# Two edits to a four-layer graph and expert kernel: a narrower wait in front of the adjacency product, and the slot-table filling moved among the second stage's weight loads

## The chip, the cores and the metric

The kernel runs on one core of one Trainium2 chip. Its time is the device time of one execution in microseconds (us). A run of it is timed three times, and the median is what a change is measured by. One further execution is recorded by the hardware profiler; all rows below are from that one.

A core has five engines that run side by side, each with its own list of instructions in a fixed order: PE (TensorE: matrix products and transposes, results in PSUM), DVE (VectorE), ACT (ScalarE), POOL (GpSimd) and SP (SyncE, which here only issues transfers). An instruction can wait until a semaphore has reached a number. Everything behind it in the same engine's list waits too.

## The reference

The input is x, 32 graphs of 256 nodes with 128 numbers each (8192 tokens), and for each graph a 256x256 matrix adj. Four layers follow each other, each in the form x + layer(layernorm(x)):

```
x = x + L0_gnn(layernorm(x), adj)   # h = LN(x); x + relu((adj @ h) @ W_rel + b + h @ W_root)
x = x + L0_ffn(layernorm(x))        # per graph: 2 of 8 experts, gelu MLP 128 -> 256 -> 128, then LN
x = x + L1_gnn(layernorm(x), adj)   # elu(gate * f_hom + (1 - gate) * f_het)
x = x + L1_ffn(layernorm(x))        # per token: 2 of 8 experts, silu-gated MLP 128 -> 341 -> 128

# L1_gnn
norm  = (adj.sum(-1) + 1e-6) ** -0.5
f_hom = (adj @ ((x @ theta) * norm)) * norm
f_het = x @ W_h
gate  = sigmoid(x @ W_t + b_t)
```

In L0_ffn the two experts are picked once for a whole graph. In L1_ffn they are picked for each token, so the kernel sorts the tokens by expert first.

## The kernel before

A tile is one graph: 256 tokens, two blocks of 128 partitions. There are 32 tiles, in two halves of 16, and four stages, one for each layer:

- **Stage 1** (L0_gnn, tiles 0 to 31, the first 135 us or so) also transposes each adjacency matrix and stores it to DRAM (`adjT_dram`).
- **Stage 2** (`ffn0`): per tile two experts. PE makes the hidden layer (L1387) of tile n, then the output (L1399) of tile n - 1.
- **Stage 3** (`gnn1`): a pipeline of steps, one tile apart or more. In every tick PE does, in this order, the transposes of a new tile (L1422) and of one nearly finished (L1427), the adjacency product (L1436), the router logits (L1444) and the three projections (L1456).
- **Stage 4** (`ffn1`): tokens gathered by expert in 144 groups of 128.

Stage 2 and 3 run for half 0 (about 142 to 200 us and 205 to 278 us), then for half 1 (about 278 to 355 us and 365 to 465 us). The numbers `M_HOM` = 5, `M_O` = 6 and so on say how many ticks after a tile's first step the adjacency product and the output step come. During half 1 POOL also sends the tokens of half 0 to their slots (`dispatch`, L586), two indirect transfers for each block of 128 tokens.

**The adjacency product and its reader.** L1436 writes PSUM bank `ps[6]`, and there is one such bank. DVE reads it in three steps per tile that each raise the semaphore `c_o` by one: L1146 reads `ps[6]` and writes `dd` in SBUF; L1159 and L1166 work on `dd` alone. Between them DVE does statistics for other tiles. Before L1436 of tile m the kernel waits with `reused(pe, c_o, m, 1, per=3)`, that is for `c_o >= 3 * m`: all three steps of the tile before.

**The slot table.** `slots_dram` has 144 x 128 rows of 132 numbers, and a row that gets no token must hold a filler row (zeros, an expert number of -1, a target out of bounds). `load_pad(block, part)` (L437) writes the filler: 18 x 128 rows of 528 bytes, 1188 KB in one transfer, four for each half's block. They must be done before POOL's first `dispatch` of that block.

**SP's list.** All these transfers are issued by SP, in this order for half 0: `load_experts(0)` to `load_experts(15)` (each two W1 and two W2 blocks of 128 KB, for one tile; the buffers hold four tiles, so number n waits until tile n - 4 has passed L1399), with the first four `load_adjT` (256 KB each) behind number 7; then `load_adjT(4)` to `load_adjT(15)`, each waiting for L1436 of the tile four before, with one `load_pad` behind each of the first four; the weights of tiles 16 to 19 stand among the last of these. Half 1 has the same form with tiles 20 to 31. Every fourth tile a `load_b2` of 256 KB stands ahead of the weights.

Of the kernel before, what the change touches and what calls it, by code (L numbers as in the profile page):

```python
# [56 lines left out]
def reused(eng, done, m, depth, per=1):  # L57

    if not isinstance(m, int) or m >= depth:
        eng.wait_ge(done, (m - depth + 1) * per)  # L60


def build(nc, x, adj, W_rel, b_rel, W_root, g_gamma, g_beta, Wr, br, W1, b1, W2, b2, f_gamma, f_beta,
# [7 lines left out]
    T = S // P  # L71
    NT = B * T
    E, _, F = W1.shape
    FC = F // P
    K = 2
# [12 lines left out]
    with ctx:  # L88
# [250 lines left out]
        def within(n, lag, half):  # L339

            return half * HB <= n - lag < (half + 1) * HB

        def nth(n, lag, half):

            return half * NQ + n - lag - half * HB
# [15 lines left out]
        def _(sp):  # L361
# [50 lines left out]
            def load_b2(n):  # L412
                sp.dma_start(b2b[:, bass.ds(n, 4)].rearrange("p b c -> p (b c)"), b2w_dram[bass.ds(n, 4)].rearrange("b c -> (b c)").unsqueeze(0).to_broadcast([P, 4 * D])).then_inc(r_b2b, 16)

            def load_experts(n):
                u = n % 4
                if n == 2:
                    sp.wait_ge(wp_ps, E)
                reused(sp, f_y, n, 4)
                if u == 0 and n > 0:  # L420
                    sp.wait_ge(f_xb, n - 3)
                    load_b2(n)
                both = sp.value_load(eidx[0:1, n:n + 1], min_val=0, max_val=E * E - 1)
                for k, e in enumerate((both % E, both // E)):
                    sp.dma_start(W1b[:, u, k], W1[bass.ds(e, 1)].rearrange("o d f -> d (o f)")).then_inc(w_in[u], 16)
                    sp.dma_start(W2b[:, u, k], W2[bass.ds(e, 1)].rearrange("o (c p) d -> p (o c) d", p=P)).then_inc(w_in[u], 16)
                if n == 3:
                    sp.wait_ge(r_b2d, 16)
                    load_b2(0)

            def load_adjT(n):
                reused(sp, c_hom, n, 4)
                sp.dma_start(AT[:, n % 4].rearrange("p t i -> p (t i)"), adjT_dram[n]).then_inc(at_in[n % 4], 16)

            def load_pad(block, part):
                first = (block * NGB + part * (NGB // 4)) * P
                sp.dma_start(slots_dram[first:first + NGB // 4 * P].rearrange("(g p) c -> p g c", p=P),  # L437
                             pad_row[:].unsqueeze(1).to_broadcast([P, NGB // 4, ROW])).then_inc(d_pad[block], 16)

            sp.wait_ge(pad_out, 4)  # L440
            for half in range(BLOCKS):
                base = half * HB
                for n in range(base + 4 * half, base + HB):
                    load_experts(n)
                    if half == 0 and n == 7:
                        for u in range(4):
                            sp.wait_ge(at_out[u], 16 * (B // 4))
                        for m in range(4):
                            load_adjT(m)
                for n in range(base + 4, base + HB):  # L450
                    load_adjT(n)
                    if n < base + 8:
                        load_pad(half, n - base - 4)
                    if half == 0 and n >= HB - 4:
                        load_experts(n + 4)
                if half == 0:
                    for n in range(HB, HB + 4):
                        load_adjT(n)
# [802 lines left out]
        def _(pe):  # L1261
# [148 lines left out]
            def gnn1(n, half):  # L1410
                first, second = within(n, M_ZT, half), within(n, M_Z3T, half)
                if first or second:
                    at = nth(n, M_ZT, half)
                    if at > 0:
                        pe.wait_ge(c_xT, at)
                    if first:
                        m = n - M_ZT
                        if m == HB:
                            pe.wait_ge(q_done, 1)
                        pe.wait_ge(c_z, m + 1)  # L1420
                        for t in range(T):
                            last = pe.transpose(ps[0][:, t * P:(t + 1) * P], z[:, m % 2, t], ident[:])  # L1422
                    if second:
                        m = n - M_Z3T
                        pe.wait_ge(c_z3, m + 1)
                        for t in range(T):
                            last = pe.transpose(ps[0][:, S + t * P:S + (t + 1) * P], rows_sb[:, m * T + t, 0:D], ident[:])  # L1427
                    last.then_inc(c_zt, 1)
                m = n - M_HOM
                if within(n, M_HOM, half):  # L1430
                    pe.wait_ge(at_in[m % 4], m // 4 * 16 + 16)
                    pe.wait_ge(c_f1, m + 1)
                    reused(pe, c_o, m, 1, per=3)
                    for t in range(T):
                        for j in range(T):
                            last = pe.matmul(ps[6][:, t * D:(t + 1) * D], AT[:, m % 4, j, t * P:(t + 1) * P], hrel[:, m % 2, j, 0:D], start=(j == 0), stop=(j == T - 1))  # L1436
                    last.then_inc(c_hom, 1)
                m = n - M_LG
                if within(n, M_LG, half):
                    at = nth(n, M_LG, half) + M_Z3T - M_ZT  # L1440
                    pe.wait_ge(c_xT, at + 1)
                    reused(pe, c_lg, m, 1)
                    for t in range(T):
                        last = pe.matmul(ps[7][:, t * E:(t + 1) * E], turned[:, at % 2, S + t * P:S + (t + 1) * P], cols[:, 2:2 + E], start=True, stop=True)  # L1444
                    last.then_inc(c_lgp, 1)
                m = n - M_P
                if within(n, M_P, half):
                    at = nth(n, M_P, half)
                    pp = PS[:, 2 + 2 * (m % 2):4 + 2 * (m % 2)]
                    if m % HB == 0:  # L1450
                        pe.wait_ge(c_wc, 1)
                        pe.wait_ge(f_sum, (m + HB) * 2)
                    pe.wait_ge(c_xT, at + 1)
                    reused(pe, c_pr, m, 2)
                    for t in range(T):
                        last = pe.matmul(pp[:, t, 0:3 * D], turned[:, at % 2, t * P:(t + 1) * P], Wc[:].rearrange("p a c -> p (a c)"), start=True, stop=True)  # L1456
                    last.then_inc(c_p, 1)

            for t in range(TICKS):
                if t == ROUTING + 3:  # L1460
                    ranks(0)
                over_halves(ffn0, gnn1, t)
# [66 lines left out]
```

## Time and profile before

| | us |
|---|---|
| three runs | 861.87, 864.43, 865.8 |
| median of the three | 864.43 |
| the profiled execution | 862.26 |
| its span, from first to last instruction | 860.2 |

| engine | busy us | share of the span |
|---|---|---|
| PE matmul | 703.4 | 82% |
| POOL | 543.3 | 63% |
| DVE | 519.3 | 60% |
| ACT | 473.3 | 55% |

The mean granted TensorE clock over the span is 0.918 of full speed. The first table says that the profiled execution is 2.17 us below the median of the timed ones, and that 2.06 us of it lie outside the span. The second is an average over stages with different limits: PE is near full in stages 2 and 4 and waits in stage 3. The rows further down are taken stage by stage for that reason. In a row of instructions the number in brackets at the end is the time the engine stood idle just before it and what ended that, with a name and line.

### The profile page before, as it was taken

The numbers are of one execution on the slowest core, as the hardware profiler recorded it, in microseconds if no ns is written. First come the engines' busy times: TensorE is split into PE (matmuls) and PEld (weight loads), VectorE is DVE, ScalarE is ACT, GpSimd is POOL, SyncE is SP. The second block draws the span as 40 slices with busy tenths as digits, with TensorE's granted clock in tenths as the row PEclk, the third lists the DMA queues.
The fourth block names the chain that finished last, engine by engine and source line by source line (L and its number), as shares of the span: only waits on it lengthen the run. The fifth ranks groups of instructions, "written<-read, shape, count | busy, mean of one in ns | idle before, by whom it ended". The sixth has DMA issues, their size and how long they took to land.

```text
span 860.2 us, 20564 instructions
## 1 busy us (share of the span) xinstructions
PE 703.4 (82%) x4302; PEld 574.7 (67%) x4303; DVE 519.3 (60%) x2643; ACT 473.3 (55%) x1268; POOL 543.3 (63%) x791
## 2 busy tenths in 40 slices
PE   4999988995878979456773399999999999999960
PEld 3888877994566968324553288776677787878750
DVE  4878742668877499637665654444444555655625
ACT  2576776884666866456662055444445555555540
POOL 6999963667864445887577367777775444444440
PEclk9999997997998989878995599999999999999995
DMA  6986613750973234039211122222222233333318
GB/s 198 283 271 195 185 67 111 216 165 1 227 205 103 91 106 142 26 100 267 72 57 42 48 74 78 80 79 78 73 79 61 60 104 100 91 114 93 94 50 287
DMA packets 116033, 102.69 MB, mean 119 GB/s; under 512 B 13278, under 2 KB 98531, under 8 KB 115976
## 3 DMA queue, kind: packets, MB, share of 16 engines
q1 hardware_dynamic: 105064, 82.89, 34.8%
q0 software_dynamic: 8736, 17.08, 6.0%
q10 hardware_dynamic: 2176, 2.10, 0.7%
q8 instruction: 18, 0.29, 0.1%
q14 instruction: 39, 0.32, 0.1%
HBM read 62.64 MB, written 40.42 MB: 120 GB/s over the span
## 4 chain that ended last, share of the span: by engine, by line
PE 48%; POOL 19%; DVE 15%; issue 9%; DMA 4%; ACT 3%; SPq 1%; ACTq 0%; POOLq 0%; DVEq 0%
PE PS L1481 10%; PE PS L1503 8%; PE PS L1504 8%; POOL slots_dram L586 5%; PE PS L1495 4%; PE PS L1387 4%; PE PS L1436 4%; PE PS L1399 3%; POOL q L533 3%; POOL xx L546 3%; POOL rstd L551 2%; POOL y_dram L631 2%; DVE AJ L1146 2%; DMA y_dram<-W2b,scatter_i 2%; PE PS L1488 2%
## 5 line engine op out<-in xcount | busy, mean ns | idle before, releaser
L631 POOL DMA_INDIRECT y_dram<-W2b,scatter_i x144 | 143.6, 997 | 126.9 <-ACT W2b L822 111.3
L1218 DVE TENSOR_TENSOR xb<-PS,W2b 128x341 f32<-128x341 f32 x144 | 74.2, 515 | 137.5 <-ACT W2b L814 136.6
L586 POOL DMA_INDIRECT slots_dram<-rows_sb,slot_i x128 | 126.6, 989 | 43.6 <-issue 33.6
L1481 PEld LDWEIGHTS PS<-w2T,yb 128*128 128x128 f32 (+1 forms) x864 | 112.3, 190 | 50.9 <-issue 43.8
L1481 PE MATMUL PS<-w2T,yb 128*128 (+1 forms) x864 | 124.4, 280 | 7.7 <-ACT yb L828 7.5
L814 ACT ACTIVATE W2b<-PS 128x341 f32<-128x341 f32 x144 | 65.7, 456 | 102.4 <-PE PS L1504 102.1
L1503 PE MATMUL PS<-w1T,W2b 128*128 x288 | 107.8, 456 | 0.0
L1504 PE MATMUL PS<-w3T,W2b 128*128 x288 | 107.3, 455 | 0.0
L822 ACT ACTIVATE W2b<-PS,gate 128x128 f32<-128x128 f32 x144 | 53.0, 368 | 88.0 <-PE PS L1481 64.7
L1504 PEld LDWEIGHTS PS<-w3T,W2b 128*128 128x128 f32 x288 | 55.3, 192 | 28.3 <-issue 0.9
L1495 PE MATMUL PS<-ident,xb 128*128 128x128 f32 x432 | 70.5, 272 | 0.0
L828 ACT ACTIVATE yb<-PS 128x384 f32<-128x384 f32 x144 | 69.5, 483 | 0.7
L1387 PE MATMUL PS<-rows_sb,W1b 128*128 128x256 f32 x256 | 66.7, 408 | 0.8 <-DMA W2b<-in_L_ffn_W 0.8
L1399 PEld LDWEIGHTS PS<-W2b,gT 128*128 128x128 f32 x512 | 62.8, 194 | 6.3 <-ACT gT L743 4.8
L1399 PE MATMUL PS<-W2b,gT 128*128 128x128 f32 x512 | 63.5, 278 | 3.8 <-DVE yb L989 1.9
L1436 PE MATMUL PS<-hrel,AT 128*128 128x128 f32 x256 | 38.9, 299 | 31.8 <-DVE AJ L1166 31.0
L743 ACT ACTIVATE gT<-PS,b1s 128x256 f32<-128x256 f32 x128 | 51.9, 471 | 19.7 <-PE PS L1387 19.7
L609 POOL TENSOR_TENSOR rstd<-qc,minus_half 128x2 f32<-128x2 f32 (+1 forms) x48 | 41.5, 864 | 27.6 <-DVE nmc L1176 27.1
L1436 PEld LDWEIGHTS PS<-hrel,AT 128*128 128x128 f32 x256 | 33.7, 205 | 37.6 <-issue 37.6
L1387 PEld LDWEIGHTS PS<-rows_sb,W1b 128*128 128x128 f32 x256 | 50.4, 207 | 7.6 <-DMA W2b<-in_L_ffn_W 1.0
L1495 PEld LDWEIGHTS PS<-ident,xb 128*128 128x128 f32 x432 | 52.2, 141 | 0.3 <-issue 0.3
L1456 PE MATMUL PS<-Wc,hT 128*128 128x384 f32 x128 | 52.3, 534 | 0.0
(260 smaller groups left out, 1599.4 us busy)
## 6 DMA issues: line engine op xcount, KB each, us to landing
slots_dram<-pad_row SPq DMA_DIRECT2D x8, 1188.0 KB, 9.9
W2b<-slots_dram SPq DMA_DIRECT2D x144, 66.0 KB
AJ<-in_adj SPq DMA_DIRECT2D x32, 256.0 KB, 3.2
adjT_dram<-AT SPq DMA_DIRECT2D x32, 256.0 KB, 3.1
W1b<-in_L_ffn_W SPq DMA_DIRECT2D x64, 128.0 KB, 2.2
W2b<-in_L_ffn_W SPq DMA_DIRECT2D x64, 128.0 KB, 2.4
AT<-adjT_dram SPq DMA_DIRECT2D x32, 256.0 KB, 3.2
X<-in_x SPq DMA_DIRECT2D x32, 128.0 KB, 3.8
```

Of the source, the lines that this page charges most:

```text
L586: gp.indirect_dma_start(slots_dram, bass.IndirectOffsetOnAxis(ap=slot_i[:, j, k:k + 1].bitcast(mybir.dt.uint32), axis=0), rows_sb[:, j], N ...
L631: gp.indirect_dma_start(y_dram, bass.IndirectOffsetOnAxis(ap=scatter_i[:, m:m + 1].bitcast(mybir.dt.uint32), axis=0), YS[:, v], None, boun ...
L814: act.activation(sg[:, v % 2], ps[1 + v % 2][:, 0:H], ACT.Silu).then_inc(e_silu, 1)
L828: act.activation(hhT[:, v % 2].rearrange("p c s -> p (c s)"), ps[5][:, 0:HC * P], ACT.Copy).then_inc(e_hT, 1)
L1218: dve.tensor_tensor(hh[:, v % 2, 0:H], ps[3 + v % 2][:, 0:H], sg[:, v % 2], ALU.mult).then_inc(e_hh, 1)
L1387: last = pe.matmul(ps[2 + n % 2 * K + k][:, c * S:(c + 1) * S], W1b[:, n % 4, k, c * P:(c + 1) * P], X0T[:, n * S:(n + 1) * S], start=True ...
L1399: last = pe.matmul(ps[(1, 6)[m % 2]][:, at:at + D], gT[:, m % 2, k, c, t * P:(t + 1) * P], W2b[:, m % 4, k, c], start=(c == 0), stop=(c == ...
L1436: last = pe.matmul(ps[6][:, t * D:(t + 1) * D], AT[:, m % 4, j, t * P:(t + 1) * P], hrel[:, m % 2, j, 0:D], start=(j == 0), stop=(j == T - 1))
L1481: last = pe.matmul(ps[6 + v % 2][:, 0:D], hhT[0:h, v % 2, c], w2T[0:h, bass.ds(e_of_y, 1), c].rearrange("p o d -> p (o d)"), start=(c == 0 ...
L1495: last = pe.transpose(ps[5][:, c * P:(c + 1) * P], hh[:, v % 2, c * P:(c + 1) * P], ident[:])
L1503: pe.matmul(ps[1 + v % 2][:, 0:H], xsT[:, v % 2], w1T[:, bass.ds(e_of_h, 1)].rearrange("p o h -> p (o h)"), start=True, stop=True)
L1504: pe.matmul(ps[3 + v % 2][:, 0:H], xsT[:, v % 2], w3T[:, bass.ds(e_of_h, 1)].rearrange("p o h -> p (o h)"), start=True, stop=True).then_in ...
```

## The change

Two edits. The wait in front of the adjacency product asks for `c_o >= 3 * m - 2`, the first of the three steps of tile m - 1, and for nothing at tile 0. And the `load_pad` calls leave the loop of `load_adjT` and stand in the loop of `load_experts`, behind the weights of tiles 6, 8, 10 and 12 of each half.

```
@@ SP, loop of load_experts @@
                 for n in range(base + 4 * half, base + HB):
                     load_experts(n)
+                    if n >= base + 6 and n % 2 == 0 and n < base + 14:
+                        load_pad(half, (n - base - 6) // 2)
                     if half == 0 and n == 7:
...
@@ SP, loop of load_adjT @@
                 for n in range(base + 4, base + HB):
                     load_adjT(n)
-                    if n < base + 8:
-                        load_pad(half, n - base - 4)
                     if half == 0 and n >= HB - 4:
                         load_experts(n + 4)
...
@@ PE, gnn1 @@
                     pe.wait_ge(at_in[m % 4], m // 4 * 16 + 16)
                     pe.wait_ge(c_f1, m + 1)
-                    reused(pe, c_o, m, 1, per=3)
+                    if m > 0:
+                        pe.wait_ge(c_o, m * 3 - 2)
```

SP's list before, where half 0 goes over from weights to adjacency blocks (`W2b` is the weight buffer, `AT` the adjacency buffer, `c_hom` counts finished adjacency products):

```order
L426 DMA W2b<-in_L_ffn_W 128x2x128
L433 DMA AT<-adjT_dram 128x512 [waits c_hom]
L437 DMA slots_dram<-pad_row 128x18x132
L433 DMA AT<-adjT_dram 128x512 [waits c_hom]
L437 DMA slots_dram<-pad_row 128x18x132
L433 DMA AT<-adjT_dram 128x512 [waits c_hom]
L437 DMA slots_dram<-pad_row 128x18x132
L433 DMA AT<-adjT_dram 128x512 [waits c_hom]
L437 DMA slots_dram<-pad_row 128x18x132
L433 DMA AT<-adjT_dram 128x512 [waits c_hom] x5
```

Before, each of the four fillings stands behind an adjacency block that itself waits for stage 3.

SP's list of the changed kernel, at the weights of tiles 6 and 7 of half 0 and what follows them (`f_y` counts tiles that have passed L1399, `at_out` the stores of stage 1):

```order
L426 DMA W2b<-in_L_ffn_W 128x2x128
L437 DMA slots_dram<-pad_row 128x18x132
L423 TENSOR_LOAD eidx [waits f_y]
L423 ISA x2
L425 ISA
L425 DMA W1b<-in_L_ffn_W 128x256
L426 DMA W2b<-in_L_ffn_W 128x2x128
L425 ISA
L425 DMA W1b<-in_L_ffn_W 128x256
L426 DMA W2b<-in_L_ffn_W 128x2x128
L433 DMA AT<-adjT_dram 128x512 [waits at_out2,at_out3,at_out1,at_out0]
L433 DMA AT<-adjT_dram 128x512 x3
```

The first filling now stands ahead of the weights of tile 7 and of the first four adjacency blocks. The same holds for the other three fillings and the weights of tiles 9, 11 and 13. On PE no instruction moves; the lines behind the edit count one higher (L1436 becomes L1437).

## Rows read from the trace of the kernel before

**Rows 1.** Stretches: us, PE, PEld, DVE, ACT, POOL busy, clock, DMA share, GB/s

```profile
218.00:243.00 25.00, 19.61 (x112) 14.32 (x111) 22.13 (x121) 17.33 (x51) 20.06 (x36) 1.00 1.13 266
165.00:168.00 3.00, 3.00 (x24) 2.85 (x23) 2.06 (x12) 2.91 (x8) 2.07 (x5) 1.00 0.94 308
```

**Rows 2.** Waits in stage 3 of half 0, half 1, POOL: us, times, longest

```profile
PE PS L1436 <- DVE AJ L1166: 10.6, 13, 1.5
...
PE PS L1436 <- DVE AJ L1166: 20.4, 13, 3.7
...
POOL rstd L609 <- DVE nmc L1176: 13.2, 11, 4.2
```

**Rows 3.** PE in order of time, one tick of half 0: start, duration

```profile
245.47 1.13 PE L1436 MATMUL PS<-hrel,AT 128*128 128x128 f32 x8 [0.81 <-DVE AJ L1166]
...
249.58 1.13 PE L1436 MATMUL PS<-hrel,AT 128*128 128x128 f32 x8 [0.81 <-DVE AJ L1166]
```

**Rows 4.** DVE in order of time, the same tick

```profile
247.46 0.59 DVE L1146 SCALAR_TENSOR_TENSOR AJ<-PS,norm,xx 128x128 f32<-128x128 f32 x2
...
249.04 0.39 DVE L1166 SCALAR_TENSOR_TENSOR AJ<-AJ,xx 128x256 f32<-128x256 f32 x1
...
251.09 0.17 DVE L1129 TENSOR_SCALAR b2b<-PS 128x16 f32<-128x16 f32 x1 [0.98 <-PE PS L1444]
```

**Rows 5.** Groups by line of 219 to 238 us; DVE in time there

```profile
L1436 PE MATMUL PS<-hrel,AT 128*128 128x128 f32 x47 | 6.7, 284 | 4.6 <-DVE AJ L1166 4.6
...
L1166 DVE SCALAR_TENSOR_TENSOR AJ<-AJ,xx 128x256 f32<-128x256 f32 x6 | 4.0, 668 | 0.1
...
231.03 0.61 DVE L1146 SCALAR_TENSOR_TENSOR AJ<-PS,norm,xx 128x128 f32<-128x128 f32 x2 [0.24 <-PE PS L1436]
```

**Rows 6.** ACT and DVE in order of time, half 1

```profile
413.42 0.63 ACT L766 ACTIVATE hrel<-PS,norm 128x128 f32<-128x128 f32 x2 [3.87 <-PE PS L1456]
...
422.69 0.63 ACT L766 ACTIVATE hrel<-PS,norm 128x128 f32<-128x128 f32 x2 [1.87 <-PE PS L1456]
...
417.67 0.59 DVE L1146 SCALAR_TENSOR_TENSOR AJ<-PS,norm,xx 128x128 f32<-128x128 f32 x2
...
419.25 0.39 DVE L1166 SCALAR_TENSOR_TENSOR AJ<-AJ,xx 128x256 f32<-128x256 f32 x1
```

**Rows 7.** POOL in order of time, half 1

```profile
424.25 1.08 POOL L609 TENSOR_TENSOR rstd<-qc,minus_half 128x4 f32<-128x4 f32 x1 [0.63 <-DVE nmc L1176]
...
429.08 1.08 POOL L609 TENSOR_TENSOR rstd<-qc,minus_half 128x4 f32<-128x4 f32 x1 [1.01 <-DVE nmc L1176]
```

**Rows 8.** SP's issues; issues by name: count, KB, us to landing

```profile
217.93 0.43 SPq L437 DMA_DIRECT2D slots_dram<-pad_row  x1
...
220.45 1.17 SPq L433 DMA_DIRECT2D AT<-adjT_dram  x1
...
232.65 0.44 SPq L437 DMA_DIRECT2D slots_dram<-pad_row  x1
...
slots_dram<-pad_row SPq DMA_DIRECT2D x1, 1188.0 KB, 7.7
...
AT<-adjT_dram SPq DMA_DIRECT2D x1, 256.0 KB, 5.5
...
slots_dram<-pad_row SPq DMA_DIRECT2D x1, 1188.0 KB, 10.0
```

**Rows 9.** Stage 2, half 0: SP, landing, PE

```profile
159.01 0.77 SPq L426 DMA_DIRECT2D W2b<-in_L_ffn_W  x1
...
W2b<-in_L_ffn_W SPq DMA_DIRECT2D x2, 128.0 KB, 2.6
...
189.24 1.89 PE L1387 MATMUL PS<-rows_sb,W1b 128*128 128x256 f32 x8
```

**Rows 10.** Stage 2, half 1: SP and PE in order of time

```profile
297.30 0.38 SPq L426 DMA_DIRECT2D W2b<-in_L_ffn_W  x1
...
305.70 1.89 PE L1387 MATMUL PS<-rows_sb,W1b 128*128 128x256 f32 x8
```

More of the change, by code:

```diff
@@ L444, in _ @@
                     load_experts(n)
+                    if n >= base + 6 and n % 2 == 0 and n < base + 14:
+                        load_pad(half, (n - base - 6) // 2)
                     if half == 0 and n == 7:
@@ L451, in _ @@
                     load_adjT(n)
-                    if n < base + 8:
-                        load_pad(half, n - base - 4)
                     if half == 0 and n >= HB - 4:
@@ L1432, in gnn1 @@
                     pe.wait_ge(c_f1, m + 1)
-                    reused(pe, c_o, m, 1, per=3)
+                    if m > 0:
+                        pe.wait_ge(c_o, m * 3 - 2)
                     for t in range(T):
```

## Prediction

> **What bounds the kernel now.** I read the table of slices first. PE is full in stage 2 of half 0 and through stage 4, and gappy in both runs of stage 3. So the two edits touch different kinds of stretch: the wait sits where PE is idle, the moved transfers go where PE is full and the queue is what may starve it. Then the waits: in stage 3 the largest wait of PE that the edit can touch is the one in front of L1436. It was ended by DVE's third step L1166 13 times in each half, for 10.6 us in half 0 and 20.4 us in half 1 [rows 2]. The reader should see that the releaser is always L1166, not L1146, which alone reads the bank. Last, the transfers: while the fillings run, the 16 DMA engines are full and move 266 GB/s [rows 1], yet PE has no wait there that a transfer ended. Where they stand now, they are hidden.
>
> **The wait, half 0.** One tick runs from 245.47 to 249.58: 4.11 us, 0.81 of them idle [rows 3]. Take the idle time away and PE's own work is 3.30 us, the new floor. Can it be reached? L1146 begins at 247.46 and takes 0.59, so the bank is free at 248.05; L1166 begins at 249.04, ends at 249.43, and L1436 follows 0.15 later [rows 4]. The new wait ends near 248.2, while PE is still busy until 248.77 (249.58 less 0.81). So the whole 0.81 goes, and PE is late next. DVE's own work is 4.11 less its pause of 0.98, or 3.13 us [rows 4]; it would just keep up.
>
> In the first six ticks less comes back. They hold 4.6 of the 10.6 us, but there DVE pauses for only 0.24 us in a tick, because L1166 takes 0.668 us on average and not 0.39 [rows 4, 5]. DVE is the next bound, so I count four pauses of 0.24 us, 1.0. Sum: 10.6 - 4.6 + 1.0 = 7.0 us. The bounds are 1 us, if DVE holds everywhere, and 10.6.
>
> These long steps fall beside POOL's work, and a tighter tick packs the two engines closer. In the Trainium skill, "GPSIMD Engine Reference", section "1. Specifications", VectorE and GpSimd share their SBUF interfaces and contend when a VectorE instruction has two SBUF inputs, as L1166 has. The 0.668 against 0.39 agrees. By that rule every tick could cost DVE 0.28 more, 3.41 in place of 3.30, and half 0 would give about 6 and not 7; that changes no other number here.
>
> **The wait, half 1.** Here PE's idle time is not the loss itself, because ACT stands in the loop. ACT starts a tile's copies when PE's projections end (413.42), does the row and z work, the copy of the transposes and the exponential; DVE adds that to X, runs L1146 at 417.67 and L1166 until 419.64; then L1436, and the projections of two ticks later let ACT start again at 422.69 [rows 6]. That is 9.27 us for two ticks. With the new wait L1436 could start at 417.67 + 0.59 + 0.15 = 418.41 and not at 419.79: 1.38 us less in 9.27, or 0.69 a tick, which leaves 3.95. Next comes POOL with its two dispatches: from 424.25 to 429.08 less a pause of 1.01, 3.82 us a tick [rows 7]. So 3.95 is just possible. Thirteen ticks waited: 13 x 0.69 = 9.0 us. The ceiling is POOL's pauses, 13.2 us in all [rows 2]; the floor is 0, if POOL or ACT holds the pace.
>
> **The fillings leave stage 3.** Worth 0: no wait of PE there ended on a transfer. With 3.30 us ticks the adjacency blocks have four ticks to land and would still have been in time. What they could have cost a faster stage 3 is no longer to be feared; that is why the gains above are not cut.
>
> **The fillings enter stage 2, half 0.** This is the cost. One filling is 1188 KB, 1.217 MB, so four are 4.87 MB. First, the queue is served in order: the adjacency block issued at 220.45, 2.5 us behind a filling, landed at 225.95, right after the filling itself at 225.63 [rows 8]. So weights behind a filling wait for all of it. Four fillings with an adjacency block between each landed from 225.63 to 242.65: 5.67 us for each pair of 1.479 MB, 261 GB/s [rows 8], which agrees with the 266 [rows 1].
>
> Now the sum. The weights of tile 6 are issued by 159.01 and land 2.6 later, at 161.6. Tile 13, the last behind a filling, starts L1387 at 189.24 [rows 9]: 27.6 us. In that time the queue must bring, by the shapes in the code, the weights of tiles 7 to 13 (7 x 0.524 = 3.67 MB), four adjacency blocks (1.05), two bias blocks (0.52) and the four fillings (4.87): 10.11 MB. At 266 GB/s that is 38.0 us, so tile 13 is 10.4 us late. The queue does not run dry meanwhile: weights n are issued once tile n - 4 has passed L1399, and the late tiles are never more than a filling behind. Behind tile 13 PE keeps its pace, so the 10.4 us stay.
>
> Bounds: at the best rate seen, 308 GB/s [rows 1], 32.8 us and a loss of 5.2. At the other end each filling holds the queue for the 10.0 us that it took when others stood ahead [rows 8]: 40 + 5.24 MB at 266 = 59.7, a loss of 32. I take 10.4, since the 266 was measured on these fillings mixed with loads. PE's pauses of some 2 to 3 us can drop its clock for a tile; in half 1 of stage 3 the shorter pauses should save as much, and I count neither.
>
> **Half 1.** The weights of tile 22 are issued at 297.30 and land at about 299.9. Filling and the weights of tile 23, 1.74 MB, take 6.5 us at 266: 306.4, against L1387 of tile 23 at 305.70 [rows 10]. I count 1 us. The other three fall where DVE's routing holds PE, and hide. Between 0 and 4 us.
>
> **Sum.** -7.0 - 9.0 + 10.4 + 1.0 = -4.6 us. The profiled execution took 862.26, of which 860.2 were span, so its like would take 857.7. It lies 2.17 below the median of the three runs; against that median, 864.43, I forecast 859.8, rounded 860.
>
> **The rivals.**
> *Slower: the fillings come one at a time.* If late tiles issue their weights late, each filling meets an empty queue and costs the 7.7 us that the first of them took [rows 8]. Then 4 x 7.7 + 19.7 - 27.6 = 22.9 us lost in stage 2, and the total is 864.43 - 16 + 22.9 + 1 = 872. The change loses from 5.7 us a filling on (4 x 5.7 + 19.7 - 27.6 = 15). For it: the 7.7, and stalls that lower PE's clock. Against it: the 5.67 a pair. Chance 0.16.
>
> *ACT or POOL takes the wait's place in half 1.* Then its 9 us do not come: 864.43 - 7 + 11.4 = 868.8. For it: POOL's floor of 3.82 lies only 0.13 below my 3.95, and ACT waits for POOL's results within the tick. Against it: POOL's pauses of 13.2 us. Chance 0.12.
>
> *The queue is faster than 266.* Writes of fillings and reads of weights overlap, as in the 308 GB/s stretch, and the loss is 5.2: 864.43 - 16 + 5.2 + 1 = 854.6. Chance 0.17. The Trainium skill, "DMA: Bandwidth & Descriptors", section "Specifications", puts the limit of one core to DRAM at about 358 GB/s; by that the 10.11 MB would take 28.2 us and the loss would be 0.6, a total of 850. No stretch here shows more than 308, and the one with fillings 266.
>
> *The wait is not what it seems.* L1436 also waits for its operand from ACT and its block from DRAM; if one of these ended as late, nothing is gained, and 864.43 + 11.4 = 876. Against it: L1166 is the releaser 26 times, and L1436 follows it by the same 0.15. Chance 0.03.
>
> **How the numbers follow.** My forecast has 0.52, and its own range is 855 to 865. A measurement of this kernel can tell about 0.5%, 4.3 us, from no change: 860.1 to 868.75. Faster: half of the forecast (0.26) and all of the faster queue, 0.43. Slower: most of the first rival, half of the second and the last, 0.22. The rest, 0.35, lies between. The range takes in the faster queue's 854.6 and reaches the first rival's 872 but for its far half: 853 to 871.
>
> **What would show it.** In the changed profile PE in half 0 of stage 3 should run ticks of 3.3 us with next to no wait in front of the product, and the releaser that is left should be L1146. In half 1 the ticks between the two ACT starts should be near 3.95 us. In stage 2 of half 0, L1387 should wait for W1 or W2 transfers at tiles 7, 8, 9, 11 and 13, some 10 us in all, with the DMA share near full. Wrong would be: no such waits (a faster queue), waits above 15 us in all, or ticks in half 1 still above 4.6.

## The result, and the profile after

The changed kernel takes 856.64 us (median of 11 runs, 852.93 to 859.75) where the kernel before, run beside it, takes 865.8 (11 runs, 861.87 to 871.23). The ratio is 0.9883, with a 95% interval of 0.9855 to 0.9911: 9.2 us less. The forecast was 4.6 less. The two profiled executions differ by only 2.5 us, 862.26 against 859.75, because the first lies low among its like and the second is the slowest of its eleven; a part of what lies behind this is found below.

I cut both traces at PE's rows: the first L1387 (start of stage 2), L1387 of tile 15, the first L1387 of half 1, the first L1422 of half 1, and the first L1406 behind it. In us:

| | start | stage 2, half 0 | stage 3, half 0 | stage 2, half 1 | stage 3, half 1 | rest |
|---|---|---|---|---|---|---|
| before | 142.55 | 53.72 | 81.88 | 87.69 | 108.89 | 385.45 |
| after | 144.04 | 64.43 | 74.76 | 88.07 | 99.99 | 386.38 |
| difference | +1.5 | +10.7 | -7.1 | +0.4 | -8.9 | +0.9 |
| predicted | 0 | +10.4 | -7.0 | +1.0 | -9.0 | 0 |

Waits in the changed kernel's stage 3 (half 0, then half 1, then POOL in half 1: total us, times, longest), against [rows 2]. The product is now L1437:

```profile
PE PS L1437 <- DVE AJ L1146: 3.3, 5, 1.0
...
PE PS L1437 <- DVE AJ L1146: 9.7, 10, 2.7
...
POOL rstd L609 <- DVE nmc L1176: 2.8, 3, 1.8
```

The releaser is L1146, as predicted. POOL's pauses fell from 13.2 to 2.8 us.

One pair of ticks of half 1, ACT and DVE, then PE, in order of time (start, duration, what was done, idle time before), against [rows 6]:

```profile
413.54 0.63 ACT L766 ACTIVATE hrel<-PS,norm 128x128 f32<-128x128 f32 x2 [0.64 <-PE PS L1457]
421.44 0.63 ACT L766 ACTIVATE hrel<-PS,norm 128x128 f32<-128x128 f32 x2 [0.65 <-PE PS L1457]
...
413.67 0.59 DVE L1146 SCALAR_TENSOR_TENSOR AJ<-PS,norm,xx 128x128 f32<-128x128 f32 x2
...
414.40 1.13 PE L1437 MATMUL PS<-hrel,AT 128*128 128x128 f32 x8 [0.47 <-DVE AJ L1146]
```

From 413.54 to 421.44 are 7.90 us for two ticks, 3.95 each; the sum said 7.89. The product starts 0.14 behind the end of L1146 (413.67 + 0.59).

Later in half 1 POOL is the bound. Its step L609 waits for DVE for the last time at 419.93, where the kernel before has seven more such waits from 424.25 on; and behind the last product PE waits for ACT, which waits for POOL (POOL, then PE, in order of time; a row without a bracket had no wait):

```profile
423.90 1.32 POOL L609 TENSOR_TENSOR rstd<-qc,minus_half 128x4 f32<-128x4 f32 x1
428.07 1.29 POOL L609 TENSOR_TENSOR rstd<-qc,minus_half 128x4 f32<-128x4 f32 x1
...
453.10 0.69 PE L1427 MATMUL PS<-ident,rows_sb 128*128 128x128 f32 x2 [2.15 <-ACT hT L798]
...
456.59 0.69 PE L1427 MATMUL PS<-ident,rows_sb 128*128 128x128 f32 x2 [2.15 <-ACT hT L798]
```

From the first product of half 1 to the last it is 59.39 us in place of 70.66, 11.3 less. From there to the end of the stage it is 27.6 in place of 25.3, 2.4 more.

Stage 2 of half 0: SP's issues, then PE's L1387 of tiles 7, 9 and 13, then the stretch from 160 to 202 (columns as in [rows 1]):

```profile
161.33 0.46 SPq L437 DMA_DIRECT2D slots_dram<-pad_row  x1
162.66 1.65 SPq L425 DMA_DIRECT2D W1b<-in_L_ffn_W  x1
...
171.82 0.46 SPq L437 DMA_DIRECT2D slots_dram<-pad_row  x1
173.09 3.13 SPq L425 DMA_DIRECT2D W1b<-in_L_ffn_W  x1
...
170.85 3.09 PE L1387 MATMUL PS<-rows_sb,W1b 128*128 128x256 f32 x8 [1.96 <-DMA W2b<-in_L_ffn_W]
...
182.70 3.78 PE L1387 MATMUL PS<-rows_sb,W1b 128*128 128x256 f32 x8 [2.89 <-DMA W2b<-in_L_ffn_W]
...
201.34 1.99 PE L1387 MATMUL PS<-rows_sb,W1b 128*128 128x256 f32 x8 [1.44 <-DMA W2b<-in_L_ffn_W]
```

```profile
160.00:202.00 42.00, 35.71 (x212) 32.61 (x211) 23.72 (x108) 27.91 (x71) 23.79 (x38) 0.88 1.07 264
```

The DMA engines are full and move 264 GB/s, as in [rows 1]. PE waits at three tiles for 6.3 us in all, and two tiles whose L1387 takes 3.09 and 3.78 in place of 1.89 ran at the lower clock. Tile 13 begins 12.1 us later than in [rows 9].

### The profile page after: what moved, and what is told of

It is laid out like the page before. It is cut to its first block, busy times and chain, and to the rows that moved or that the text cites. A ratio compares the mean times of both kernels' runs of the same rounds, so it can differ in the third digit from the quotient of the medians.

```text
span 857.7 us, 20564 instructions
## 1 busy us (share of the span) xinstructions
PE 702.6 (82%) x4302; PEld 574.4 (67%) x4303; DVE 524.1 (61%) x2643; ACT 474.1 (55%) x1268; POOL 547.3 (64%) x791
## 4 chain that ended last, share of the span: by engine, by line
PE 47%; POOL 19%; DVE 14%; issue 8%; DMA 5%; ACT 4%; SPq 2%; ACTq 0%; POOLq 0%; DVEq 0%
PE PS L1482 11%; PE PS L1504 8%; PE PS L1505 8%; POOL slots_dram L586 5%; PE PS L1496 5%; PE PS L1387 4%; POOL q L533 3%; PE PS L1399 3%; POOL xx L546 3%; DMA y_dram<-W2b,scatter_i 2%; POOL rstd L551 2%; PE PS L1489 2%; PE PS L1457 2%; DVE AJ L1146 1%; POOL rstd L609 1%
## 5 line engine op out<-in xcount | busy, mean ns | idle before, releaser
L1387 PE MATMUL PS<-rows_sb,W1b 128*128 128x256 f32 x256 | 67.9, 413 | 8.5 <-DMA W2b<-in_L_ffn_W 8.5
L1399 PEld LDWEIGHTS PS<-W2b,gT 128*128 128x128 f32 x512 | 65.3, 201 | 9.1 <-ACT gT L743 7.4
L1399 PE MATMUL PS<-W2b,gT 128*128 128x128 f32 x512 | 65.8, 285 | 6.3 <-DVE yb L989 4.9
L1387 PEld LDWEIGHTS PS<-rows_sb,W1b 128*128 128x128 f32 x256 | 50.4, 207 | 15.8 <-DMA W2b<-in_L_ffn_W 9.2
L1489 PE MATMUL PS<-ident,W2b 128*128 128x128 f32 x144 | 40.0, 278 | 11.6 <-issue 11.1
L609 POOL TENSOR_TENSOR rstd<-qc,minus_half 128x2 f32<-128x2 f32 (+1 forms) x48 | 42.6, 887 | 9.8 <-DVE nmc L1176 8.9
L1437 PE MATMUL PS<-hrel,AT 128*128 128x128 f32 x256 | 36.9, 289 | 14.1 <-DVE AJ L1146 13.1
```

Source lines behind the costliest of these rows:

```text
L1387: last = pe.matmul(ps[2 + n % 2 * K + k][:, c * S:(c + 1) * S], W1b[:, n % 4, k, c * P:(c + 1) * P], X0T[:, n * S:(n + 1) * S], start=True ...
L1399: last = pe.matmul(ps[(1, 6)[m % 2]][:, at:at + D], gT[:, m % 2, k, c, t * P:(t + 1) * P], W2b[:, m % 4, k, c], start=(c == 0), stop=(c == ...
```

## The experiments

Each ran on the same chip as the kernel before, in turn with it. The groups e1 to e4, e5 to e8, e9 to e11 and e12 have runs of the kernel before of their own, so differences are compared, not times. The stages of all traces, cut as above; the last column is the median less that of the kernel before beside it, with the interval of the ratio:

| kernel | start | s2 h0 | s3 h0 | s2 h1 | s3 h1 | us, ratio |
|---|---|---|---|---|---|---|
| e1 wait only | 144.28 | 53.08 | 74.86 | 86.90 | 99.54 | -17.6, 0.977 to 0.983 |
| e2 fillings only | 144.47 | 63.33 | 81.89 | 87.65 | 108.90 | +11.1, 1.010 to 1.017 |
| e3 changed, again | 144.91 | 66.33 | 73.52 | 86.83 | 100.02 | -8.8, 0.986 to 0.992 |
| e4 fillings in gaps | 145.43 | 54.33 | 73.95 | 87.35 | 99.28 | -18.0, 0.977 to 0.983 |
| e6 thin fillings | 143.31 | 62.43 | 73.53 | 86.93 | 100.03 | -13.8, 0.980 to 0.987 |
| e7 middle step | 145.80 | 62.81 | 76.28 | 87.75 | 105.71 | +1.0, 0.999 to 1.005 |
| e8 ACT's queue | 144.93 | 65.20 | 73.59 | 87.45 | 100.09 | -8.0, 0.989 to 0.994 |
| e9 light DVE | 142.18 | 63.28 | 68.32 | 87.43 | 99.38 | -14.9, 0.979 to 0.987 |
| e12 light POOL | 146.24 | 64.07 | 67.88 | 87.46 | 99.44 | -13.7, 0.978 to 0.988 |
| e5 before again | 142.96 | 54.98 | 81.33 | 86.73 | 108.01 | |
| e10 before again | 144.61 | 54.36 | 80.98 | 87.43 | 114.01 | |
| e11 before again | 142.91 | 54.83 | 80.76 | 87.32 | 114.80 | |

The theory: the wait gives its terms, the fillings take theirs, and the two add. The main rivals: the fillings had to leave stage 3 once its ticks are faster; or their cost in stage 2 is not bytes over bandwidth.

**e1, the wait alone.** In the kernel before:

```
-                    reused(pe, c_o, m, 1, per=3)
+                    if m > 0:
+                        pe.wait_ge(c_o, m * 3 - 2)
```

> The kernel before with the new wait alone; the fillings stay in stage 3. Theory (the terms add, and fillings in stage 3 stay hidden): stage 3 gives 7 us in half 0 and 9 in half 1, stage 2 is as before, so about 16 us less than the kernel before, 1.8% (13 to 16). Rival (with ticks of 3.3 us the adjacency blocks come too late behind the fillings, so the move was needed): PE waits for a transfer at the product in the first ticks of each half, and the time is no better than that of the changed kernel, about 9 us less than before, 1.0%.

847.74 us, 17.6 less: the theory, and about 9 us better than the changed kernel (17.6 less against 8.8 in e3). The rival is not quite empty: one product waits for its adjacency block behind the fillings (PE in order of time).

```profile
239.42 1.13 PE L1437 MATMUL PS<-hrel,AT 128*128 128x128 f32 x8 [0.30 <-ACT hrel L766]
244.70 1.16 PE L1437 MATMUL PS<-hrel,AT 128*128 128x128 f32 x8 [1.98 <-DMA AT<-adjT_dram]
249.56 1.06 PE L1437 MATMUL PS<-hrel,AT 128*128 128x128 f32 x8
```

These two ticks take 5.28 and 4.86 where the changed kernel has 3.78 and 3.57. From the first product of half 0 to the last it is 49.50 us, against 47.45 in the changed kernel. By the table the whole stage is 0.1 to 1.3 us longer than in the two traces of the changed kernel. By the medians, moving the fillings costs 11.1 us with the old wait (e2) and 8.8 with the new one (856.54 less 847.74). So the move saves some 2 us in stage 3, which the prediction had at 0, and pays about 10 in stage 2.

**e2, the fillings alone.** The changed kernel with the old wait:

```
-                    if m > 0:
-                        pe.wait_ge(c_o, m * 3 - 2)
+                    reused(pe, c_o, m, 1, per=3)
```

> The changed kernel with the old wait; only the fillings are moved to stage 2. Theory (the queue's 264 GB/s makes the weights late whatever stage 3 does): 11 us more than the kernel before, 1.3%, with 10 to 11 us between tile 6 and tile 15 of stage 2 in half 0. Rival (the 10.6 us that the changed kernel's trace shows there is an unlucky execution, as its time is above the median by 3 us, and the mean cost is half of that): 4 to 6 us more, 0.6%.

876.43 us, 11.1 more: the theory. L1387 waits in this trace at tiles 7, 8, 9, 11 and 13, the five that the prediction named, for 9.5 us:

```profile
170.71 1.99 PE L1387 MATMUL PS<-rows_sb,W1b 128*128 128x256 f32 x8 [1.67 <-DMA W2b<-in_L_ffn_W]
176.05 1.99 PE L1387 MATMUL PS<-rows_sb,W1b 128*128 128x256 f32 x8 [1.56 <-DMA W2b<-in_L_ffn_W]
182.68 1.99 PE L1387 MATMUL PS<-rows_sb,W1b 128*128 128x256 f32 x8 [2.85 <-DMA W2b<-in_L_ffn_W]
...
191.73 1.99 PE L1387 MATMUL PS<-rows_sb,W1b 128*128 128x256 f32 x8 [1.75 <-DMA W2b<-in_L_ffn_W]
...
200.67 1.99 PE L1387 MATMUL PS<-rows_sb,W1b 128*128 128x256 f32 x8 [1.65 <-DMA W2b<-in_L_ffn_W]
```

No tile runs at the lower clock here, two do in the changed kernel's trace, and yet tile 13 begins at 200.67 against 201.34. It fits that the queue catches up while PE is slow, so that the next wait is shorter or gone and the queue sets the end.

**e3, the changed kernel again.** No edit.

> The changed kernel as it is, for a comparison on the same chip and a second trace. Theory: about 857 us, 5 to 9 us less than before; stage 2 of half 0 again 10 to 11 us longer than in the kernel before, stage 3 again 7 and 9 us shorter. Rival (the 9 us by the medians come from a cheaper stage 2 than the first trace shows): stage 2 of half 0 only 4 to 6 us longer.

856.54 us, 8.8 less. Stage 2 of half 0 is again over 10 us longer (11.3 to 12.6 more than in the four traces of the kernel before). The rival falls: the larger gain of the medians is not in stage 2.

**e4, the fillings in gaps.** The new wait, no filling in the loop of `load_experts`, and (shortened)

```
+            def load_then_pad(n, u):
+                load(n, u)
+                if isinstance(n, int) and n in (35, 37, 39):
+                    load_pad(0, (n - 35) // 2)
+            pipeline(sp, B, L_STORE, load_then_pad, peel=20)
+            load_pad(0, 3)
...
+                    if half == 0 and n in (6, 8, 10, 12):
+                        load_pad(1, (n - 6) // 2)
```

> The new wait, with the fillings of half 0 issued behind the last stores of stage 1, where the DMA engines are nearly idle from 118 to 134 us, and those of half 1 behind the adjacency blocks of ticks 6 to 12 of half 0. Theory (the cost of a filling is the load that stands behind it when PE needs it): stage 2 of half 0 is as fast as before or starts up to 2 us late, stage 3 gives its 16 us, in all 14 to 17 us less than before and about the time of the kernel with the wait alone. Rival (the four fillings are still in the queue when the first weights are issued at 134.65, and these come 8 to 10 us late): 6 to 8 us less than before, no better than the changed kernel.

847.35 us, 18.0 less, the best time here though not to be told from e1's. The stretch from 118 to 134 us, where the DMA engines of the kernel before are nearly idle, is filled (the kernel before, then e4; columns as in [rows 1]):

```profile
118.00:134.00 16.00, 12.03 (x83) 10.56 (x81) 8.13 (x50) 10.35 (x37) 12.58 (x7) 0.79 0.05 18
```

```profile
118.00:134.00 16.00, 11.42 (x81) 10.09 (x80) 7.63 (x46) 10.92 (x39) 13.17 (x7) 0.81 0.99 225
```

Stage 2 of half 0 is back at 54.33, and stage 3 shows no wait of PE for a block. What e4 gains over e1 in stage 3 of half 0 (0.9) it loses in stage 2 (1.3) and before it; one trace of each can't tell such differences from chance.

**e6, thin fillings.** In the changed kernel, with the parts and the counts of the waits adapted:

```
-                    if n >= base + 6 and n % 2 == 0 and n < base + 14:
-                        load_pad(half, (n - base - 6) // 2)
+                    if n >= base + 4:
+                        load_pad(half, n - base - 4)
```

> The changed kernel, with the same bytes of fillings cut into twelve transfers of 396 KB for each half, one behind the weights of each tile from 4 (20) to 15 (31). Theory (bytes over 264 to 266 GB/s make the weights late): weights and a small filling are 0.93 MB a tile, 3.5 us at 266 GB/s, which is PE's pace of 3.51; from 149.4 on the 12.33 MB up to the weights of tile 15 take 46.3 us, to 195.7, and PE needs them at 197.4. So 0 to 2 us are lost and not 10.6: about 848 us, 16 to 18 less than the kernel before, like the wait alone. Rival (each filling costs by itself, some 2.5 us for one that stands ahead of weights): twelve of them cost 10 us or more, and the time is 857 or above.

852.18 us, 13.8 less: between the two, and the theory holds only in part. Twelve transfers do not cost more than four, so the cost by the piece falls. But 4 us remain against e1 by the differences, and in this trace stage 2 of half 0 is 9.4 us longer than e1's, where 0 to 2 were expected; the other stages are 3.3 shorter. Two of the six runs, at 847.38 and 848.02, did take the expected 848. In the trace some 7 us are lost at one place (PE's tile 8; then stretches, columns as in [rows 1]):

```profile
177.09 3.78 PE L1387 MATMUL PS<-rows_sb,W1b 128*128 128x256 f32 x8 [3.89 <-DMA W2b<-in_L_ffn_W]
```

```profile
170.00:177.00 7.00, 3.19 (x23) 2.85 (x21) 4.95 (x24) 3.47 (x9) 4.45 (x7) 0.95 1.07 325
177.00:184.00 7.00, 6.91 (x26) 6.17 (x27) 0.10 (x1) 3.21 (x8) 1.05 (x3) 0.56 0.77 215
184.00:195.00 11.00, 10.33 (x72) 9.55 (x70) 8.37 (x38) 9.52 (x24) 6.85 (x12) 1.00 0.67 193
```

Four adjacency blocks and a bias block, 1.31 MB, are issued in a bunch ahead of tile 8's weights. My average over twelve tiles hid the bunch. PE then loses three more at the lower clock (0.56), and the DMA engines fall to a share of 0.77 and 0.67: the queue has caught up, no wait follows that could be shorter for it, and these 3 us stay.

**e7, the middle step.** `pe.wait_ge(c_o, m * 3 - 1)` in place of `- 2`.

> The changed kernel, whose adjacency product waits for the middle step L1159 in place of the first L1146. Theory (what the wait gives goes by when the step ends): in half 0 L1159 ends 0.47 us before L1166 and 0.26 after PE is free, so two thirds of the 7 us come; in half 1 it ends 0.47 earlier of the 1.38, a third of the 9 us. In all 8 us less than with the old wait, 8 us more than the changed kernel: about 864 to 866. Rival (PE and POOL have enough slack that any earlier step will do): about 857, as the changed kernel.

867.05 us, 1.0 more than the kernel before where e3 has 8.8 less: 9.8 above the changed kernel for the 8 expected, so the theory and not the rival. By stages, against e2's old wait, half 0 gives 5.6 us (4.7 expected, two thirds of 7) and half 1 gives 3.2 (3.0 expected, a third of 9). What the wait is worth goes by the time at which the awaited step ends. Like the kernel before, this one has executions at a lower mean clock (7 of 12 at 0.912 or less, see e10 below), so a part of the 9.8 is clock.

**e8, ACT's queue.** Behind the GELU of tiles 3, 5, 7 and 9 of half 0, on ACT (and the four taken off SP's):

```
+                    if half == 0 and n in (3, 5, 7, 9):
...
+                        first = (n - 3) // 2 * (NGB // 4) * P
+                        act.dma_start(slots_dram[first:first + NGB // 4 * P].rearrange("(g p) c -> p g c", p=P),
+                                      pad_row[:].unsqueeze(1).to_broadcast([P, NGB // 4, ROW])).then_inc(d_pad[0], 16)
```

> The changed kernel, with the four fillings of half 0 issued by ACT on its own queue behind the GELU of tiles 3, 5, 7 and 9, about when the changed kernel issues them on SP's. Theory (the DMA engines are full, and the bytes decide): the weights share the engines with the fillings and are as late at tile 13, 8 to 11 us; about 857, the changed kernel's time. Rival (the order in one queue makes the weights late, and they pass fillings that stand in another): 0 to 3 us lost in stage 2, about 848.

858.02 us, as the changed kernel within the intervals; 160 to 202 us:

```profile
160.00:202.00 42.00, 33.77 (x204) 30.44 (x203) 21.92 (x104) 27.54 (x70) 22.68 (x36) 0.92 1.04 263
```

The same 263 GB/s, and stage 2 of half 0 65.20. The order in one queue is not the cause; the bytes are.

**e9, light DVE, and e12, light POOL.** The changed kernel, half 0 of stage 3, on 8 of 128 columns, the other 120 left out, so that both compute something else: e9 in DVE's L1159, e12 in POOL's L603:

```
+                    few = slice(0, 8 if half == 0 else D)
+                    dve.scalar_tensor_tensor(dd[:, m % 2, :, few], th[:, m % 3, :, few], 1.0, dd[:, m % 2, :, few], ALU.add, ALU.mult).then_inc(c_o, 1)
```

```
+                    gp.tensor_tensor(tokens(X, m)[:, :, 0:8], tokens(X, m)[:, :, 0:8], ee[:, m % 2, :, 0:8], ALU.add).then_inc(x3_rdy, 1)
```

> The changed kernel, whose middle step L1159 in half 0 works on 8 of the 128 columns of each token tile and leaves the others out: DVE has about 0.26 us less to do in a tick (0.40 in the trace of the changed kernel, against some 0.15 for its smallest steps), PE, ACT and POOL the same. Theory (with the early wait DVE is the bound of half 0: it was busy for 35.00 of the 35.00 us from 245 to 280): stage 3 of half 0 is 2.5 to 4 us shorter, 71 in place of 73.5 to 74.8 us. Rival (PE's own 3.30 us is the floor, as the prediction had it): 0 to 1 us.

> The changed kernel, whose POOL step L603 in half 0 adds 8 of the 128 columns of each token tile and leaves the others out; DVE's work is as it was. In the trace of the changed kernel 15 DVE steps of stage 3 in half 0 take 0.5 to 0.9 us and end with an L603 or 0.3 us behind it, about one in each tick from 234 on. Theory (DVE is held up by POOL's L603, and this keeps the ticks at 3.5 to 3.8): the long DVE steps are gone, the ticks from 238 on are about 0.5 shorter, 3.1 to 3.3 us, and stage 3 of half 0 is 4 to 6 us shorter, 68 to 70 in place of 73.5 to 74.8 us. Rival (DVE's own work, or its place in the loop, is the bound, and who runs beside it doesn't matter): 0 to 1.5 us.

In the changed kernel DVE is busy all the time, and one of its steps in each tick is long, where it stands beside POOL's L603 (the stretch; then DVE and POOL in order of time, twice):

```profile
245.00:280.00 35.00, 31.31 (x199) 24.37 (x197) 35.00 (x184) 27.35 (x79) 28.96 (x48) 1.00 0.51 148
```

```profile
249.47 0.94 DVE L1181 SCALAR_TENSOR_TENSOR X<-AJ,X 128x256 f32<-128x256 f32 x1
...
249.37 0.76 POOL L603 TENSOR_TENSOR X<-X,AJ 128x256 f32<-128x256 f32 x1
...
256.48 0.69 DVE L1175 TENSOR_SCALAR qc<-mvc 128x4 f32<-128x4 f32 x1
...
256.21 0.94 POOL L603 TENSOR_TENSOR X<-X,AJ 128x256 f32<-128x256 f32 x1
```

L1181 takes 0.42 elsewhere and L1175 0.16, so each is held up by half a microsecond. L1175 ends at 257.17, L603 at 257.15; L1181 ends at 250.41, 0.28 behind L603. Not every step is held up. In the kernel before, L1146, which reads PSUM, and the statistics keep their length beside L603 (L1155 0.29 us here, 0.28 elsewhere):

```profile
247.76 0.73 POOL L603 TENSOR_TENSOR X<-X,AJ 128x256 f32<-128x256 f32 x1
...
248.15 0.29 DVE L1155 BATCH_NORM_STATS2 stc<-X 128x6 f32<-128x128 f32 x1
```

In both experiments the stretched steps are nearly all gone. Of the 14 over 0.5 us that end with an L603 or 0.3 us behind it, two are left in e9 and none in e12. Stage 3 of half 0 takes 68.32 and 67.88, 5 to 7 us less. e9 gave more than its 2.5 to 4, since it moved L603 beside other steps (L1146 above all) as well as making DVE's work smaller. e12 is the cleaner one: DVE's own work is whole, and the fourth to the tenth tick go from between 3.5 and 3.8 to between 3.0 and 3.1. That the shorter step of POOL merely releases DVE earlier is out, since DVE is still busy for 10.00 of the 10 us from 245 to 255. PE there (e12, then e9 with the stretch from 245 to 255, in which PE is busy throughout):

```profile
249.68 0.38 PE L1427 MATMUL PS<-ident,rows_sb 128*128 128x128 f32 x2
249.90 1.09 PE L1437 MATMUL PS<-hrel,AT 128*128 128x128 f32 x8
253.00 1.06 PE L1437 MATMUL PS<-hrel,AT 128*128 128x128 f32 x8
```

```profile
245.00:255.00 10.00, 10.00 (x67) 7.71 (x66) 9.23 (x66) 8.70 (x26) 9.45 (x16) 1.00 0.51 149
```

**e5, e10, e11, the kernel before again.** No edit.

> The kernel before as it is, for a second trace: its eleven runs span 861 to 869 us, with a granted clock of 0.918 at the low end and 0.909 at the high end, and the trace shown is of the low end. Theory (the part of the gain that the two traces do not show is clock, lost in stage 3 where PE waits for L1166): if the execution is one near 867, it shows stretches of stage 3 or stage 4 at the lower clock where the first trace has full clock, worth 4 to 6 us. Rival (the spread has nothing to do with the two edits): the difference lies in stage 1 or at the program's ends.

> The kernel before as it is, for a trace of one of its executions at a granted clock near 0.909. Theory (low clock comes in stage 3 of the late wait, whose kernels alone show executions below 0.913): if the execution is one of these, a stretch of stage 3 or of stage 4 behind it is at the lower clock and 3 to 6 us longer than in the first trace. Rival: the lost time lies in stage 1 or 2, or at the ends.

> The same once more, since four executions in ten are at the lower clock: as above.

e5 came at 862.19 us with clock 0.918 and told nothing apart. e10 (869.26, clock 0.904) and e11 (868.46, 0.909) did: stage 3 of half 1 takes 114.0 and 114.8 us in place of 108.0 and 108.9, and nothing else differs by as much. L1456, the projections, from 406 to 456 us (count, busy us, mean ns), and one stretch, in the first trace and in e10:

```profile
L1456 PE MATMUL PS<-Wc,hT 128*128 128x384 f32 x33 | 13.3, 524 | 0.0
```

```profile
426.00:436.00 10.00, 7.83 (x47) 5.81 (x46) 7.06 (x39) 7.22 (x22) 7.46 (x10) 1.00 0.32 94
```

```profile
L1456 PE MATMUL PS<-Wc,hT 128*128 128x384 f32 x36 | 18.9, 663 | 0.0
```

```profile
426.00:436.00 10.00, 7.61 (x40) 5.92 (x39) 6.57 (x40) 6.96 (x20) 6.09 (x9) 0.84 0.26 75
```

```profile
423.58 2.72 PE L1456 MATMUL PS<-Wc,hT 128*128 128x384 f32 x4
...
428.34 1.54 PE L1456 MATMUL PS<-Wc,hT 128*128 128x384 f32 x4
```

Over the 50 us the clock is 0.81 and not 0.91. From 420 to 440 PE is at its lower level (1.2 GHz) in every second tick of e10, where the projections take 2.72 and 2.91 us and not 1.54 (the last two rows). The waits for L1166 are as long as before (19.5 us against 20.4). The changed kernel has 1.00 from 406 to 446. The 28 executions of the kernel before beside e1 to e8 fit: 13 had a mean clock of 0.912 or less, as had 3 of 6 in e2 and 7 of 12 in e7, and none of the 41 of kernels with the early wait had less than 0.914. That the shorter pauses keep the clock up is the likeliest link, but no run here varied the pauses by themselves.

## Why the prediction was right, and where it was off

*The wait, half 1.* Right in mechanism, and -8.9 for -9.0 in size, 3.95 us a tick for 3.95 in the pair shown. But the size is two things that cancel: the ticks gave 11.3 us, and 2.4 were lost behind the last product. POOL was the next bound after all, from 421 us on: its two dispatches keep it going without a wait for DVE, a step every 3.5 to 4.2 us, against the 3.82 of the prediction. That the sum came out so close is luck. e7 confirms that the loop's price goes by when the step ends. The rival with ACT or POOL in the wait's place, by which the 9 us do not come, is out; POOL takes it only in the later ticks.

*The wait, half 0.* The sum was right (-7.1 for -7.0), two of its parts were not, and that they cancel is luck. From the start of one product to the next, the first six ticks gave 2.8 us for the 1.0 counted (2.84, 3.00 and 3.89 fell to 2.4; POOL's first L603 comes at 235.52), the nine later ones 5.4 for 6.0. A further 1.2 went ahead of the first product, in this trace alone: in e3 it is 0.1, and the stage gives 7.2 to 8.4 (by which trace of the kernel before stands against it). The fourth to the tenth tick did not reach PE's 3.30 but stayed at 3.5 to 3.8. The step that failed is "it would just keep up", said of DVE's own work of 3.13 us. The 3.13 itself holds, as e12's ticks show. But in the tick from which it was taken, L603 ran beside L1146 and the statistics, which it doesn't hold up. The page "GPSIMD Engine Reference", section "1. Specifications", of the Trainium skill had the two engines contending for shared SBUF interfaces, and I put that at 0.28 us a tick. Measured are 0.5, and on L1175 too, which by its row reads one small SBUF tile. e12 shows that L603 is the cause; by what way it holds DVE up, no run here separates. PE's 3.30 was no floor either: in e12 its ticks are 3.07 to 3.14, the product starts before the recorded end of the transposes (249.90 against 249.68 + 0.38) and takes 1.06 to 1.09, where behind a wait it takes 1.13.

*The fillings in stage 2, half 0.* Right: 10.7 us in the first trace, 8.4 to 12.6 in e2 and e3 (by which trace of the kernel before stands against them), for 10.4. Load 6 was issued by 160.6 and lands 2.6 later by [rows 9]; tile 13 starts at 201.34: 38.1 us for a predicted 38.0. Which tiles wait changes from execution to execution (7, 9, 13 here, the five named in e2), where a tile at the lower clock can take the place of a wait. That the clock was not counted ("I count neither") was harmless as long as a wait followed. In e3 tile 13 itself, the last behind a filling, ran at the lower clock, and its 1.8 us (5.30 for 3.51 to the next tile) stayed. The rival of single fillings (22.9 us) is out, and the faster queue (5.2 us) too: from 160 to 202 us the traces with fillings show 254 to 271 GB/s. The Trainium skill, "DMA: Bandwidth & Descriptors", section "Specifications", has about 358 GB/s as the limit of one core; these stretches stay well below it. "No stretch here shows more than 308" holds for the rows shown alone: three-microsecond stretches of the same trace reach 313 in stage 2 and 380 at 850 us.

*Half 1.* +0.4 for +1.0, one wait of 2.2 us at tile 23.

*The fillings leave stage 3, worth 0.* The total is not touched, since the wait's gain was counted in full. But "would still have been in time" was wrong by some 2 us: e1 shows a product waiting for its block as soon as the ticks are fast.

*The total.* -4.6 predicted, -9.2 measured; 856.64 us lies in the forecast range of 855 to 865. A part of the error is the other half of "I count neither". In the kernel before, 13 of the 28 executions had the lower mean clock, and their median is 3.6 us above that of the others (867.8 against 864.2); the two of this kind that were traced lose 5 to 6 us in stage 3 of half 1. The one that I read did not, and none of the 41 executions with the early wait has the lower mean clock. By these shares the early wait takes away another 1.7 to 2.6 us on average, an estimate. A sum over one trace could not show it; the spread of the times could have hinted at it. The other 2 to 3 us are not located: both traces of the changed kernel, at 859.75 and 859.04, are of its slowest executions. By the two first traces alone it would have been -2.5, with +1.5 of it before stage 2, where neither edit stands.

*What it leaves.* The change joins an edit worth 17.6 us with one that costs 9 to 11. The wait alone or with the fillings in idle DMA time is 1% faster than the changed kernel. Moving L603 out of DVE's way should give some of e12's 5 us; that wasn't tried.

## What to carry to other kernels

A transfer is free where the DMA engines are idle, not where nobody reads its result: look at the DMA share of the stretch it would go to, sum the bytes that must land before the first instruction that waits, and look for bunches as well as averages. When a wait goes, price the next bound with the neighbours that it will then run beside, and read more than one execution when the runs differ by as much as the change is worth.

## What the hardware showed that I had not expected

A step of DVE's L1159, L1166, L1175 or L1181 that starts while POOL's L603 (a 128x256 f32 add of two SBUF tiles) runs ends with it or 0.28 us behind: 0.94 for 0.42 us, 0.69 for 0.16. L1146, which reads PSUM, and the statistics (L1155, 0.29 for 0.28) run beside it at their usual length. With 8 columns of L603 the delays go and 5 to 7 us of stage 3 with them. In the changed kernel's trace SP's first weight load behind a filling took 1.65 to 3.13 us to issue, where most others take 0.33. And the kernel before runs the 50 us from 406 on at a mean clock of 0.91 and 0.93 in two traced executions and of 0.81 and 0.80 in two others.
